# Both planes of the attention weights converted on other engines, and the first tile's scores in two matmuls

## The diff under test

The high plane is converted by GpSimd early in the next slot, all 13 places up to head 10 and for the last head, otherwise 7 places, with the other 6 by VectorE; the low plane is converted by ScalarE. In the first query tile's scores, q high by k high and q high by k low become one matmul into two separate 128-column areas of the bank; ScalarE copies the second area to SBUF, and VectorE adds and clips. This tile moves from the second bank of scores to the third. The store of a sequence's attention and the load of x are cut in two and four transfers, sent in separate slots, and the conversions of weight chunks are cut in halves.

```diff
-BANKS = [[3], [2, 0], [1]]
-BANK_COLS = [(0, 512), (512, 1024), (1024, 1280)]
+BANKS = [[3], [2], [0, 1]]
+BANK_COLS = [(0, 512), (512, 896), (896, 1280)]
+NARROW = slice(0, P)
+NARROW_REST = slice(384, 384 + P)
-BLOCKS_DONE = [1, 3, 4]
+BLOCKS_DONE = [1, 2, 4]
...
+    GPSIMD_PLACES = 7
+    WHOLE_THROUGH = 10
+    def on_gpsimd(heads):
+        return PLACES if heads <= WHOLE_THROUGH or heads == HEADS else GPSIMD_PLACES
+    def rests(heads):
+        return max(0, min(heads, HEADS - 1) - WHOLE_THROUGH)
...
 # SyncE, turn_probs(g)
                 sp.wait_ge(pT_hi_ready, g)
+                if rests(g) > 0:
+                    sp.wait_ge(pT_hi_rest_ready, rests(g))
 # SyncE, per slot: x tile by tile, attention half by half
+                if BEHIND <= h < BEHIND + TT:
+                    load_x(b + 1, [h - BEHIND])
+                if b > 0 and STORE_FROM <= h < STORE_FROM + KT:
+                    store_half(b - 1, out_T, h - STORE_FROM)
...
 # GpSimd, first in slot(g)
+        def pT_hi(heads):
+            if heads >= BEHIND:
+                pool.wait_ge(ring_filled, USE["z", heads - BEHIND] + 1)
+            pool.wait_ge(turned_hi_landed, 16 * heads)
+            pool.tensor_scalar(pT[0][:, 0:on_gpsimd(heads), :], turned[0][:, 0:on_gpsimd(heads), :], 1.0 / PROB_SCALE, 1.0,
+                               ALU.mult, ALU.mult).then_inc(pT_hi_ready, 1)
...
 # ScalarE
-            act.wait_ge(turned_hi_landed, 16 * heads)
-            act.activation(pT[0][:, :, :], turned[0][:, :, :], ACT.Copy,
-                           scale=1.0 / PROB_SCALE).then_inc(pT_hi_ready, 1)
+            act.wait_ge(turned_lo_landed, 16 * heads)
+            act.activation(pT[1][:, :, :], turned[1][:, :, :], ACT.Copy,
+                           scale=1.0 / PROB_SCALE).then_inc(pT_lo_ready, 1)
 # ScalarE, in slot(g) ahead of the exponentials
+            if g > 0:
+                act.wait_ge(half_lo_ready, g * TT)
+            act.wait_ge(ring_filled, USE["s", g, 2] + 1)
+            act.copy(probs[:, AREA[0]:AREA[0] + P], ring[USE["s", g, 2] % RING][:, NARROW_REST]).then_inc(narrow_copied, 1)
...
 # VectorE, third bank of scores
+                if n == 2:
+                    blk = probs[:, start:start + P]
+                    dve.wait_ge(narrow_copied, g + 1)
+                    dve.tensor_scalar(probs[:, start + P:end], bank[:, P:end - start], limit, -limit, ALU.min, ALU.max)
+                    dve.tensor_tensor(blk, bank[:, NARROW], blk, ALU.add).then_inc(ring_freed, 1)
+                    dve.wait_ge(ring_freed, USE[use] + 1)
+                    dve.tensor_scalar(blk, blk, limit, -limit, ALU.min, ALU.max).then_inc(narrow_steps, 1)
+                    wait_alone(dve, narrow_steps, g + 1)
 # VectorE, after k's low plane
-            if g > 0:
-                pT_lo(g)
+            if rests(g) > rests(g - 1):
+                pT_hi_rest(g)
...
 # TensorE, scores
+                    if i == 0:
+                        both = bank[:, :].rearrange("p (a n) -> p a n", n=P)[:, 0:4:3, :]
+                        pe.matmul(both, qT[0][:, rows], kT_both[:, :, 0:P], start=True, stop=False)
+                        mm = pe.matmul(bank[:, NARROW], qT[1][:, rows], kT[0][:, 0:P], start=False, stop=True)
+                        continue
```

More of the change, by code:

```diff
@@ L89, with stored_through @@
 GATE_UP_HI_IN_SLOT = {HEADS - 6: 0, HEADS - 4: 1, HEADS - 3: 2}
+STORE_FROM = 6
+def stored_through(batches):
+    return 16 + 16 * KT * batches
 def slot_uses(g):
@@ L183, in attention_phase @@
     qT = [at(f"qT_{s}", [P, S], F32R) for s in ("hi", "lo")]
-    kT = [at(f"kT_{s}", [P, S], F32R) for s in ("hi", "lo")]
+    kT_both = at("kT_hi", [P, 2, S], F32R)
+    kT = [kT_both[:, s, :] for s in range(2)]
     zT = [at(f"zT_{s}", [P, S], F32R) for s in ("hi", "lo")]
@@ L240, in attention_phase @@
     x_loaded = sem("x_loaded")
+    x_tile_loaded = [sem(f"x_tile_loaded{t}") for t in range(TT)]
     stats_steps = sem("stats_steps")
@@ L251, in attention_phase @@
     max_ready = sem("max_ready")
+    narrow_steps = sem("narrow_steps")
+    narrow_copied = sem("narrow_copied")
     exp_done = sem("exp_done")
@@ L259, in attention_phase @@
     pT_hi_ready = sem("pT_hi_ready")
+    pT_hi_rest_ready = sem("pT_hi_rest_ready")
     pT_lo_ready = sem("pT_lo_ready")
@@ L343, in store_attention, with store_half, load_x @@
         def store_attention(b, src):
-            sp.wait_ge(out_taken, KT * (b + 2))
-            sp.dma_start(attn_T[b].rearrange("(k p) n -> p k n", p=P), src[:, :, :]).then_inc(out_T_free, 16)
-        def load_x(b):
+            for k in range(KT):
+                store_half(b, src, k)
+        def store_half(b, src, k):
+            sp.wait_ge(out_taken, KT * (b + 1) + k + 1)
+            sp.dma_start(attn_T[b, k * P:(k + 1) * P, :], src[:, k, :]).then_inc(out_T_free, 16)
+        def load_x(b, tiles):
             sp.wait_ge(hT_ready, KT * b)
-            sp.dma_start(xin[:, :, :], x[b % B].rearrange("(t p) d -> p t d", p=P)).then_inc(x_loaded, 16)
+            for t in tiles:
+                sp.dma_start(xin[:, t, :], x[b % B, t * P:(t + 1) * P, :]).then_inc(x_tile_loaded[t], 16)
         for g in range(HEADS):
             b, h = divmod(g, H)
[L354 to L360, removed]
+            if b < LAST:
+                if BEHIND <= h < BEHIND + TT:
+                    load_x(b + 1, [h - BEHIND])
+                if b > 0 and STORE_FROM <= h < STORE_FROM + KT:
+                    store_half(b - 1, out_T, h - STORE_FROM)
+            elif h == BEHIND:
+                store_attention(b - 1, out_T)
+                load_x(b + 1, [0, 1])
+            elif h == BEHIND + 1:
+                load_x(b + 1, [2, 3])
+                sp.wait_ge(out_T_free, stored_through(LAST))
+                sp.dma_start(h_full[:, :, :], attn_T[0].rearrange("(k p) n -> p k n", p=P)).then_inc(attn_loaded, 16)
             if GATE_UP_FROM <= g < GATE_UP_FROM + 4:
@@ L407, in layernorm @@
                                    ALU.mult, ALU.add).then_inc(x_normed, 1)
+        def pT_hi(heads):
[4 more added lines that the diff above has]
+                               ALU.mult, ALU.mult).then_inc(pT_hi_ready, 1)
         def slot(g):
             b, h = divmod(g, H)
+            if g > 0:
+                pT_hi(g)
             for n, i in enumerate(BLOCK_ORDER):
@@ L443, in gpsimd_heads @@
             slot(g)
+        pT_hi(HEADS)
         gate_up_lo(3)
@@ L477, in half_hi, with pT_lo @@
                      probs[:, AREA[i]:AREA[i] + WIDTH[i]]).then_inc(half_hi_ready, 1)
-        def pT_hi(heads):
-            act.wait_ge(turned_hi_landed, 16 * heads)
-            act.activation(pT[0][:, :, :], turned[0][:, :, :], ACT.Copy,
-                           scale=1.0 / PROB_SCALE).then_inc(pT_hi_ready, 1)
+        def pT_lo(heads):
+            act.wait_ge(turned_lo_landed, 16 * heads)
+            act.activation(pT[1][:, :, :], turned[1][:, :, :], ACT.Copy,
+                           scale=1.0 / PROB_SCALE).then_inc(pT_lo_ready, 1)
         def pick_gates(b):
@@ L490, in take_out @@
             act.wait_ge(out_summed, b + 1)
-            act.wait_ge(out_T_free, 16 * b + 16)
+            act.wait_ge(out_T_free, stored_through(b))
             act.wait_ge(gate_picked, b + 1)
@@ L518, in slot @@
             if not ahead:
-                pT_hi(g)
+                pT_lo(g)
             half_hi(g, 0)
             if ahead:
-                hi(("k", g + 1), kT[0][:, :])
+                hi(("k", g + 1), kT[0])
             for n in range(1, TT):
@@ L551, in scalar_heads @@
         weight_hi([5])
-        hi(("k", 0), kT[0][:, :])
+        hi(("k", 0), kT[0])
         hi(("v", 0), v_part(0, 0))
@@ L561, in scalar_heads @@
         tail = Names()
-        tail.z_hi, tail.pT_hi, tail.take_out = z_hi, pT_hi, lambda: take_out(LAST, out_T_last)
+        tail.z_hi, tail.pT_lo, tail.take_out = z_hi, pT_lo, lambda: take_out(LAST, out_T_last)
         return tail
@@ L573, in vector_heads, with weight_lo @@
         dve.tensor_tensor(c_silu[:, :, :], c_sb[:, :, :], c_exp[:, :, :], ALU.mult).then_inc(c_ready, 1)
-        def weight_lo(n):
+        def weight_lo(n, halves=range(2)):
             dve.wait_ge(weights_hi, n + 1)
-            dve.tensor_tensor(weight_chunk(n, 1), chunk_of(raw, n), weight_chunk(n, 0).bitcast(F32),
-                              ALU.subtract).then_inc(weights_lo, 1)
+            dst, whole, first = weight_chunk(n, 1), chunk_of(raw, n), weight_chunk(n, 0).bitcast(F32)
+            size = dst.shape[1] // 2
+            for a in halves:
+                part = slice(a * size, (a + 1) * size)
+                dve.tensor_tensor(dst[:, part, :], whole[:, part, :], first[:, part, :], ALU.subtract).then_inc(weights_lo, 1)
         def statistics(count, tiles=range(TT), src=xin):
-            if tiles[0] == 0:
-                dve.wait_ge(x_loaded, 16 * count)
             for t in tiles:
+                dve.wait_ge(x_tile_loaded[t], 16 * (count - 1))
```

(46 more changed lines are left out.)

## The computation

```
mod = silu(c) @ wmod                       # sa, ca, ga, sb, cb, gb
h = layernorm(x) * (1 + ca) + sa
q, k, v = h @ Wq.T, h @ Wk.T, h @ Wv.T
scores = clip(q @ k.T / sqrt(128), -1024, 1024) + causal mask + slope[head] * key
x = x + ga * (softmax(scores) @ v @ Wo.T)
h = layernorm(x) * (1 + cb) + sb
u = silu(h @ w_gate) * (h @ w_up)
x = x + gb * (top2_of_4(u) @ w_down)
```

## The kernel as it stood

| | |
|---|---|
| median of three runs | 1559.78 us |
| profiled execution: its time, its span | 1560.33 us, 1558.4 us |
| TensorE busy | 1526.5 us (98%) |
| VectorE busy | 1317.3 us (85%) |
| ScalarE busy | 1130.2 us (73%) |
| GpSimd busy | 962.2 us (62%) |
| mean granted TensorE clock | 0.996 of full |
| chain of waits | PE 49%, DVE 23%, ACT 15%, issue 7% |

### One profiled run, no edit

How to read it: one execution, slowest core, us unless ns; L and a number is a source line. 1 busy time by engine, 2 the same in 40 slices (tenths; PEclk the granted TensorE clock), 3 DMA queues, 4 the chain that set the end, 5 groups by cost and what they waited for, 6 DMA issues and landing times.

```text
span 1558.4 us, 25672 instructions
## 1 busy us (share of the span) xinstructions
PE 1526.5 (98%) x8368; PEld 1328.7 (85%) x8368; DVE 1317.3 (85%) x2820; ACT 1130.2 (73%) x2516; POOL 962.2 (62%) x1208
## 2 busy tenths in 40 slices
PE   7999999999999999999999999999999999999997
PEld 6878888888888888888888888888888877888885
DVE  6888888888888888888888888888888878788888
ACT  5777787777777877787777777777777875555553
POOL 2667666766676667666766676667566754454444
PEclk9999999999999999999999999999999999999999
DMA  8455555556554645464546554655566541111100
GB/s 288 86 87 89 85 119 89 89 89 119 96 98 88 118 88 89 89 116 88 89 89 121 90 103 82 122 89 88 99 119 128 103 126 41 42 41 51 45 15 27
DMA packets 458629, 144.81 MB, mean 93 GB/s; under 512 B 435456, under 2 KB 449792, under 8 KB 458496
## 3 DMA queue, kind: packets, MB, share of 16 engines
q1 hardware_dynamic: 458496, 143.18, 47.7%
HBM read 25.70 MB, written 8.39 MB: 22 GB/s over the span
## 4 chain that ended last, share of the span: by engine, by line
PE 49%; DVE 23%; ACT 15%; issue 7%; DMA 3%; POOL 1%; SPq 0%; DVEq 0%; ACTq 0%
PE ring L791 24%; PE ring L865 8%; PE ring L1442 7%; ACT probs L512 6%; PE out_ps L879 5%; DVE probs L700 5%; DVE pT_lo L687 4%; PE out_ps L1466 3%; ACT half_hi L476 3%; DVE kT_lo L673 3%; ACT kT_hi L458 2%; ACT zT_hi L458 2%; DVE v_lo L673 2%; DVE probs L706 1%; DMA turned_hi<-half_hi 1%
## 5 line engine op out<-in xcount | busy, mean ns | idle before, releaser
L421 POOL TENSOR_TENSOR half_lo<-probs,half_hi 128x512 f16<-128x512 f32 (+3 forms) x512 | 507.7, 1022 | 18.4 <-DMA turned_lo<-half_lo 15.7
L415 POOL TENSOR_SCALAR probs<-probs,row_inv 128x512 f32<-128x512 f32 (+3 forms) x512 | 265.0, 537 | 405.7 <-DVE row_inv L709 405.7
L512 ACT ACTIVATE probs<-probs,neg_max 128x512 f32<-128x512 f32 (+3 forms) x512 | 284.6, 556 | 271.4 <-DVE neg_max L706 270.7
L706 DVE CUSTOM_DVE_ANT_0 probs<-probs,key_rel 128x512 f32<-128x512 f32 (+3 forms) x512 | 264.8, 536 | 56.6 <-DVE probs L700 2.0
L700 DVE TENSOR_SCALAR probs<-ring 128x512 f32<-128x512 f32 (+1 forms) x384 | 227.4, 592 | 2.9 <-POOL half_lo L421 2.3
L476 ACT CAST half_hi<-probs 128x512 f16<-128x512 f32 (+3 forms) x512 | 207.8, 458 | 3.5 <-DMA turned_hi<-half_hi 2.8
L482 ACT ACTIVATE pT_hi<-turned_hi 128x1664 fp32r<-128x1664 f16 x128 | 204.4, 1597 | 0.0
L1070 POOL TENSOR_TENSOR kept_lo<-hid,kept_hi 128x512 fp32r<-128x512 f32 x62 | 103.4, 1694 | 141.8 <-ACT kept_hi L1134 141.8
L687 DVE TENSOR_SCALAR pT_lo<-turned_lo 128x1664 fp32r<-128x1664 f16 x128 | 177.3, 1385 | 1.2 <-DMA turned_lo<-half_lo 1.0
L791 PE MATMUL ring<-kT_hi,qT_hi 128*128 128x512 f32 (+3 forms) x512 | 168.7, 330 | 5.6 <-DVE kT_lo L673 5.5
L791 PE MATMUL ring<-kT_lo,qT_hi 128*128 128x512 f32 (+3 forms) x512 | 166.1, 324 | 0.0
(11 more groups left out here) (167 smaller groups left out, 4055.6 us busy)
## 6 DMA issues: line engine op xcount, KB each, us to landing
xin<-x SPq DMA_DIRECT2D x8, 512.0 KB, 4.8
attn_T<-out_T SPq DMA_DIRECT2D x7, 512.0 KB, 3.9
x<-x SPq DMA_DIRECT2D x7, 512.0 KB, 4.0
attn_in<-attn_T SPq DMA_DIRECT2D x7, 512.0 KB, 4.9
out<-y_out SPq DMA_DIRECT2D x7, 512.0 KB, 3.0
wq_raw<-wqT SPq DMA_DIRECT2D x4, 512.0 KB, 9.8
wk_raw<-wkT SPq DMA_DIRECT2D x4, 512.0 KB, 10.4
wv_raw<-wvT SPq DMA_DIRECT2D x4, 512.0 KB, 10.9
```

The source lines that it names most:

```text
L415: pool.tensor_scalar(blk, blk, row_inv[:, n:n + 1], PROB_SCALE, ALU.mult, ALU.mult).then_inc(probs_ready, 1)
L421: pool.tensor_tensor(half[1][:, cols], probs[:, AREA[i]:AREA[i] + WIDTH[i]], half[0][:, cols], ALU.subtract).then_inc(half_lo_ready, 1)
L512: act.activation(blk, blk, ACT.Exp, bias=neg_max[:, i:i + 1], scale=-1.0, accum_out=row_sum[:, n:n + 1]).then_inc(exp_done, 1)
L706: dve.tensor_tensor_reduce(blk, blk, key_rel[:, S - WIDTH[i]:S], -SLOPE[h], 3e38, ALU.add, ALU.min, neg_max[:, i:i + 1]).then_inc(max_read ...
```

## Timing with the edit

Change in run time: +4.6%.

The changed kernel takes 1631.66 us (median of four runs, 1631.52 to 1632.79), against 1560.65 us for the kernel before on the same chip: ratio 1.0458, 95% interval 1.044 to 1.0477. It is 71 us slower, where 12 us faster was forecast. The profiled execution took 1632.79 us, its span is 1631.0 us.

What follows compares the result with a forecast made beforehand. TensorE, back to back in the heads phase, was taken to bound: 9 to 14 us saved over 128 heads, smaller loads and split weight conversions about cancelling. The sum was 1559.8 less 12 us, near 1548 us; range 1538 to 1564 us.

Steps and rivals of the forecast that it cites:

- TensorE's saving: First query tile's scores: two matmuls instead of three save 0.07 to 0.11 us per head, 9 to 14 us over 128.
- The round trip gets 0.2 us shorter: From one head's first clip to the next's: about 9.2 us before, some 0.2 us shorter, so TensorE keeps its saving.
- The delay of the first tile's exponential: First tile's exponential waits for a 256-column clip, addition and second clip: 0.5 us later than 3.76 us after first clip.
- VectorE's conversion: VectorE swaps the low plane's 13 places (1.36 us) for 6 of the high plane's, about 0.65 us.
- The high plane off ScalarE: GpSimd, idle 2.30 us before normalization, converts 7 places in 1.4 us; ScalarE swaps conversions and adds a short copy.
- Release of buffers and smaller loads: Earlier release of the high plane's buffer and x in four loads may save 1 to 3 us of stalls.
- split weight work: Weight conversions cut in halves cost about as much as the 1 to 3 us that earlier release and smaller loads save.
- The strongest way to end slower: GpSimd's conversion waits for the value product, the copy for the low half; exponentials slip: 9.4 us heads, 1572 us; slower 0.20.

## Looking back

### Why the prediction was wrong

**Main cause.** The merged matmul saves 0.10 us of TensorE per head, and pays with work in the loop of VectorE and ScalarE from one head's first clip to the next one's, which had no slack against TensorE: 9.27 us before, 9.85 us after in the heads shown. With the first tile in three matmuls again, and all the rest of the change in place, the kernel took 1577.7 us instead of 1631.7; with the conversions put back and the merged matmul kept it still took 1624.6 us. The kernel before took 1560.7 us.

The 71 us, from kernels that each have one part more (every figure is the difference of two measured medians; the kernel with the moved tile spread by 7 us over its four runs, so the second and third figures are less certain than their sum of 56 us):

| part of the change | us |
|---|---|
| weight conversions in halves and smaller transfers | +8.1 |
| first tile moved to the third bank of scores | +19.6 |
| two matmuls, copy, addition, second clip | +36.5 |
| conversions moved to GpSimd, VectorE and ScalarE | +7.0 |

The last figure is a balance: by the traces the moved conversions save 7 us in the first ten heads, where VectorE has no place of the attention weights to convert beside its weight chunks, and cost 12 us afterwards. Without the split tile they cost 9 us, again with some 6.5 us saved in the first ten heads.

**TensorE's saving: right.** A step of 0.07 to 0.11 us per head was forecast, since a 128-column matmul goes at the pace of its weight load. The tile went from 0.28 to 0.18 us, 0.10 us less. The Trainium skill's page "TensorE: Matmul & The Clock Gate", section "LDWEIGHTS (loading the stationary operand)", gives columns over 1.2 in ns for a weight load, an estimated 107 ns for 128 columns; by the starts of the first tile's weight loads in the kernel before, 0.11 us apart, the trace agrees, though the record of each is 0.19 us long.

**The round trip gets 0.2 us shorter: this step failed.** It got 0.58 us longer in the heads shown and 0.55 us in the mean. The round trip before had been put at about 9.2 us, hardly less than TensorE's 9.26 us a head; it is 9.27 us, so there was nothing to spare. Both terms of the sum were mis-sized:

- The delay of the first tile's exponential was put at 0.5 us and measured 1.03 us in the head shown (3.81 to 4.84 us after the first clip), 0.81 us in the mean. The serial operations give 0.48 us, as forecast: with the two matmuls kept and the old conversions put back the exponential starts 4.29 us after the first clip. 0.17 us of it come from standing behind the third bank's clip, the rest from the addition and the second clip. What the forecast left out is that both parts of the change meet. In the head shown GpSimd's conversion ran from 706.04 to 706.98 us, and the 128-column reduction started at 706.26 and took 0.85 us instead of 0.29; this happened in 60 of the 117 heads from the eleventh on, and each time the reduction ended 0.13 to 0.14 us after the conversion. The forecast counted GpSimd's idle time (2.30 us before its normalization) and never asked what VectorE does in it. Making GpSimd wait until that reduction is over brought the time from 1631.7 to 1603.3 us. The Trainium skill's page "SBUF — State Buffer", section "Who interferes with whom", says that a VectorE instruction with two SBUF inputs contends with a GpSimd instruction that reads SBUF, and that whoever issues first keeps the shared pair for the whole instruction. The reduction has two SBUF inputs; by that rule, the trace agrees, in the other order too: in nine heads the conversion started during the reduction, which kept its 0.29 us, and the conversion took 0.96 to 1.18 us instead of 0.94.
- VectorE's conversion was to shrink from 1.36 to 0.65 us, by places. It took 0.88 us in the head shown, 0.94 us on average, so this end of the loop got 0.48 to 0.50 us shorter, not 0.7.

**The high plane off ScalarE: not weighed.** GpSimd's normalization follows the conversion in program order, and the conversion waits for the transposed plane to land: 4.0 us after its issue at the median, 5.8 us at most. In 24 of the 117 heads from the eleventh on the transpose took 5.6 to 5.8 us, and most of these heads last about 10.4 us. With three matmuls for the first tile and the new conversions, the kernel of 1577.7 us, 22 heads are late in this way and are together 16 us longer than the same heads with the old conversions; the other 95 from the eleventh on are 4 us shorter, and the first ten 6.5 us. So by the traces this wait is what the conversions cost without the split tile, though no run took it away.

**Release of buffers and smaller loads to give 1 to 3 us, split weight work to cost about as much: wrong.** With the smaller transfers and the split weight work alone the kernel took 1568.5 us, 8 us more, lost in the first ten heads. The weight conversions cost them: a chunk in two halves took 1.0 us more of VectorE than in one piece, and the heads in which no split transfer ran are 0.9 us longer as well. No run had one of the two alone, and none shows the earlier release of the buffer by itself.

**The strongest way to end slower** named a head of 9.4 us and 1572 us, with GpSimd's conversion late behind the value product and the copy held behind the low half (0.14 us a head over 128 heads would be 18 us, so 1578 us). The direction was that of the result, the mechanism was not, so it came near by luck. The copy did wait for the low half, but in steady heads the 512-column exponential starts 0.3 us after the copy has ended and 0.04 us after its own maximum, so the copy held nothing. GpSimd's conversion waited for the turned plane in 107 of 127 cases, and for the value product in 10. Its chance of 0.20 was too small for a loop that was known to be within 0.1 us of TensorE's pace.

### What to carry to other kernels

When an engine's 98% and a loop through two others come to the same time per stage, a saving on the busy engine is worth nothing until the loop is shorter, and every operation put into the loop costs its full length, times the number of stages. Before work is moved into another engine's idle time, look at what runs beside it there: here VectorE and GpSimd were each priced alone, and a conversion of 0.94 us added 0.56 us to a reduction on the loop in every second head. Of operations that wait for the same input, put first the one whose result another engine waits for: this order alone was worth 30 us of the 71.

### What the runs showed of the hardware

- A two-input reduction of VectorE in SBUF took 0.29 us for 128 columns alone and 0.85 us beside a GpSimd conversion that had started 0.22 us earlier; for 256 columns 0.42 us and 0.81 us. VectorE's clips out of PSUM kept their durations beside the same conversion (0.42 us for 256 columns). Where the conversion started while the 128-column reduction was running, in nine heads of the changed kernel, the reduction kept its 0.29 us and the conversion took 0.96 to 1.18 us.
- GpSimd converted 896 float16 columns to float32 in 0.94 us, where its normalization of 1280 float32 columns in four pieces took 2.06 us; the forecast had 1.4 us from the latter's pace.
- A two-input subtraction of VectorE over half a weight chunk (512 columns) took 0.69 us before the heads phase and 1.41 us beside GpSimd's subtraction of the low half.
